# Attention layer and mixture of experts on one core: five of eight experts taken 512 tokens at a time

## The chip, the core and the metric

One core of a Trainium2 chip. The time is the device time of one launch in microseconds (us). TensorE (PE) multiplies, PEld is its weight load, VectorE (DVE), ScalarE (ACT) and GpSimd (POOL) do the rest, SyncE (SP) issues most DMAs.

## The reference

512 tokens x of width 128. First an attention layer over 512 neighbours with 8 heads and a mask (edge type and mask are both `adj`), then, on the layer-normed result, 8 experts of which each token keeps the best two:

```
x = x + gnn(layernorm(x), h_neigh, adj, adj, Wq, bq, Wk, bk, Wv, bv, Wo, bo, E)
xt = layernorm(x)
probs = softmax(xt @ Wr + br);  top_p, top_idx = top_k(probs, 2);  weights = top_p / top_p.sum()
xn = (xt - mean) * rsqrt(var + 1e-5)
xe[e] = xn * ln_g[e] + ln_b[e]
h = gelu(einsum('end,edh->enh', xe, W1) + b1)          # 128 -> 512
y = einsum('enh,ehd->end', h, W2) + b2                 # 512 -> 128
x = x + sum over the two chosen e of weights * y[e]
```

The kernel computes all 8 experts for all tokens and multiplies by a weight that is zero for those not chosen.

## The kernel before, in words

The work is in five engine programs that wait for each other by semaphores; each engine takes its own instructions in program order. The tokens are two halves of 256 (`TOK`), each two tiles of 128.

Attention goes in four units (half, group of four heads). TensorE's loop over n = 0 to 31 (lines 640 to 673) makes masked transposed scores in one of three PSUM banks, ScalarE takes their exponential (line 773), TensorE multiplies the values (`weighted_values`, line 490), and VectorE meanwhile finds the row maxima of later scores (line 914). The output of a unit is evacuated (`output`, line 775), transposed, normalised by VectorE (`normalise`, line 927), and per half transposed, projected (`project`, line 522), added and normed (`second_norms`), transposed again and routed (`route`, `router`, `router_b`). Small results all use one bank, `MISC`; each use waits for the last one to be read (`misc_free`, line 462).

The experts are the loop of lines 676 to 702: 64 chunks, n = 0 to 63, in jobs of four. Job m is the pair (half, expert) = (m // 8, m % 8), chunk c of it is 128 of the 512 hidden rows. `hidden(n)` (line 563) does the first layer on 256 tokens, and needs three matmuls with operands of type fp32r: the weight and the input are each split into a rounded part and the rest of it, and rounded x rounded, rounded x rest and rest x rounded are summed:

```
pe.matmul(b[:, 0:TOK], w[:, 0, :], xe_part[:, z, 0, :], start=True, stop=False)
pe.matmul(b[:, 0:TOK], w[:, 0, :], xe_part[:, z, 1, :], start=False, stop=False)
pe.matmul(b[:, 0:TOK], w[:, 1, :], xe_part[:, z, 0, :], start=False, stop=True)
```

ScalarE applies Gelu with the bias out of three rotating banks (`X_BANK`) into a ring of eight (line 822). `expert_out(n - 4)` (line 578) does the second layer on the chunk of four steps ago: hidden values as the stationary operand, `w2_sb` as the moving one, in plain float32 (each such matmul is two records in the trace), one per tile of 128 tokens, so that tokens are the rows of the result. VectorE multiplies it by the token's weight and adds it to `acc` (`add_expert`, line 1023, two instructions a job).

The splitting is shared out. The weights of the first layer: ScalarE rounds (`w1_rounded`, line 779), GpSimd subtracts (`w1_rest`, line 322), experts 0 to 3 within the attention loop and 4 to 7 in the first experts' jobs. The inputs of an expert: all on VectorE (`expert_in`, line 1007), a scale and shift, a rounding cast and a subtraction, each waiting for the one before. VectorE's order in the stage is written out in lines 1052 to 1077, with routing and norms of the second half threaded in; TensorE's threaded work is in lines 681 to 702. SP sends the row maxima into place (line 243) and behind them the second layer's weights, and stores the result (lines 249 to 257). The last job's second layer is done tile by tile (lines 705 to 712), to store one tile while the other is computed.

## Time and profile before

| | us |
|---|---|
| runs of the kernel | 122.21, 122.88, 123.47 |
| median | 122.88 |
| span of the profiled execution, first to last instruction | 120.1 |
| median less that span (outside of the first and last instruction) | 2.8 |

The span is of one profiled execution, for which no other time is listed. Busy time counts each engine's own instructions; a matmul's end is modelled, so spacing in a dense stretch tells more of its cost than its length does. An activity's length includes a start-up that overlaps the next one of the same engine where the next does not wait for it.

### The profile page before, as it was taken

The numbers are of one execution on the slowest core, as the hardware profiler recorded it, in microseconds if no ns is written. First come the engines' busy times: TensorE is split into PE (matmuls) and PEld (weight loads), VectorE is DVE, ScalarE is ACT, GpSimd is POOL, SyncE is SP. The second block draws the span as 40 slices with busy tenths as digits, with TensorE's granted clock in tenths as the row PEclk, the third lists the DMA queues.
The fourth block names the chain that finished last, engine by engine and source line by source line (L and its number), as shares of the span: only waits on it lengthen the run. The fifth ranks groups of instructions, "written<-read, shape, count | busy, mean of one in ns | idle before, by whom it ended". The sixth has DMA issues, their size and how long they took to land.

```text
span 120.1 us, 2443 instructions
## 1 busy us (share of the span) xinstructions
PE 111.4 (93%) x846; PEld 90.4 (75%) x846; DVE 79.9 (67%) x265; ACT 74.3 (62%) x160; POOL 34.9 (29%) x45
## 2 busy tenths in 40 slices
PE   6649868989999999999999999999999999999992
PEld 2224555657667566766779999999899999999991
DVE  6783998976955887515795866976977555552221
ACT  2323268954898968758689857665635655565540
POOL 5555999932121244004024413902000000000000
PEclk9975699999999999999999999999999999999999
DMA  2999500236032005050000000000000100000001
GB/s 64 298 374 358 224 0 0 26 6 176 4 94 84 3 16 167 0 152 26 0 5 0 0 0 5 3 0 0 5 0 3 44 0 5 0 0 0 5 0 44
DMA packets 8427, 6.58 MB, mean 55 GB/s; under 512 B 629, under 2 KB 6864, under 8 KB 8416
## 3 DMA queue, kind: packets, MB, share of 16 engines
q1 hardware_dynamic: 7312, 5.89, 15.6%
q0 software_dynamic: 160, 0.08, 1.4%
q10 hardware_dynamic: 944, 0.46, 1.3%
q8 instruction: 7, 0.11, 0.4%
q14 instruction: 4, 0.03, 0.1%
HBM read 6.13 MB, written 0.26 MB: 53 GB/s over the span
## 4 chain that ended last, share of the span: by engine, by line
PE 79%; DVE 9%; ACT 4%; DMA 3%; POOL 1%; issue 1%; DVEq 0%; ACTq 0%; POOLq 0%
PE bank L588 22%; PE bank L574 7%; PE bank L575 6%; PE bank L576 6%; PE bank L501 6%; PE bank L446 6%; PE bank L483 6%; PE bank L486 5%; DMA x_sb<-in_x_dram 3%; DVE maskb L903 2%; ACT KA L745 2%; PE bank L400 2%; DVE junk L914 2%; DVE xn L862 2%; PE bank L710 1%; PE bank L391 1%
## 5 line engine op out<-in xcount | busy, mean ns | idle before, releaser
L822 ACT ACTIVATE PT<-bank,cols 128x256 f32<-128x256 f32 x64 | 30.1, 476 | 19.0 <-PE bank L576 19.0
L588 PE MATMUL bank<-w_sb,PT 128*128 128x128 f32 x240 | 36.5, 274 | 0.0
L588 PEld LDWEIGHTS bank<-w_sb,PT 128*128 128x128 f32 x240 | 31.8, 190 | 0.0
L914 DVE CUSTOM_DVE_ANT_0 junk<-bank,maskb 128x512 bf16<-128x512 f32 x32 | 21.6, 696 | 6.1 <-PE bank L446 5.9
L574 PE MATMUL bank<-xe_part,w_part 128*128 128x256 f32 x64 | 23.3, 364 | 0.0
L773 ACT ACTIVATE PT<-bank 128x512 f32<-128x512 f32 x32 | 18.1, 596 | 5.8 <-PE bank L486 5.3
L1033 DVE SCALAR_TENSOR_TENSOR acc<-bank,wexp,acc 128x128 f32<-128x128 f32 x32 | 9.8, 346 | 14.8 <-PE bank L588 14.0
L486 PE MATMUL bank<-QA,KA 96*128 96x256 f32 x64 | 18.2, 377 | 0.0
L575 PE MATMUL bank<-xe_part,w_part 128*128 128x256 f32 x64 | 18.0, 282 | 0.0
L576 PE MATMUL bank<-xe_part,w_part 128*128 128x256 f32 x64 | 18.0, 281 | 0.0
L324 POOL TENSOR_TENSOR w_part<-w_sb,w_part 128x512 fp32r<-128x512 f32 x8 | 10.3, 1292 | 24.5 <-ACT w_part L781 24.5
L446 PE MATMUL bank<-KA,QA 96*128 96x512 f32 x32 | 13.3, 431 | 0.7 <-DVE mx L914 0.5
L486 PEld LDWEIGHTS bank<-QA,KA 96*128 96x128 f32 x64 | 12.5, 196 | 0.9
L574 PEld LDWEIGHTS bank<-xe_part,w_part 128*128 128x128 f32 x64 | 12.2, 191 | 0.9 <-issue 0.4
L483 PE MATMUL bank<-maskT,identb 128*128 128x512 bf16 x32 | 12.4, 388 | 0.0
L575 PEld LDWEIGHTS bank<-xe_part,w_part 128*128 128x128 f32 x64 | 12.3, 192 | 0.0
L576 PEld LDWEIGHTS bank<-xe_part,w_part 128*128 128x128 f32 x64 | 12.1, 189 | 0.0
L1018 DVE TENSOR_TENSOR xe_part<-xe,xe_part 128x256 fp32r<-128x256 f32 x16 | 8.9, 553 | 0.5
L501 PE MATMUL bank<-PT,Va 128*32 128x256 f32 x128 | 8.6, 385 | 0.0
L446 PEld LDWEIGHTS bank<-KA,QA 96*128 96x128 f32 x32 | 5.9, 188 | 2.6 <-DVE mx L914 1.2
L1015 DVE TENSOR_SCALAR xe<-xn2T,cols 128x256 f32<-128x256 f32 x16 | 6.6, 410 | 1.1 <-ACT xn2T L785 0.7
L483 PEld LDWEIGHTS bank<-maskT,identb 128*128 128x128 bf16 x32 | 3.2, 101 | 5.2 <-issue 3.4
(147 smaller groups left out, 155.8 us busy)
## 6 DMA issues: line engine op xcount, KB each, us to landing
w_sb<-in_L_ffn_W_dram SPq DMA_DIRECT2D x16, 256.0 KB, 4.5
adj_sb<-in_adj_dram SPq DMA_DIRECT2D x2, 512.0 KB, 5.3
hn_sb<-in_L_gnn_h_neigh_dram ACTq DMA_DIRECT2D x1, 256.0 KB, 3.9
x_sb<-in_x_dram SPq DMA_DIRECT2D x1, 128.0 KB, 3.2
x_sb<-in_x_dram ACTq DMA_DIRECT2D x1, 128.0 KB, 3.7
out_dram<-acc SPq DMA_DIRECT2D x1, 128.0 KB, 1.8
out_dram<-acc SPq DMA_DIRECT2D x2, 64.0 KB, 1.5
w_sb<-in_L_gnn_Wk_dram SPq DMA_DIRECT2D x1, 64.0 KB, 3.6
```

Of the source, the lines that this page charges most:

```text
L324: pool.tensor_tensor(w1_part[:, e, 1, :], w1_sb[:, e, :], w1_part[:, e, 0, :].bitcast(F32), ALU.subtract).then_inc(w1part_ready, 1)
L446: pe.matmul(bank[S_BANK[n % 2]][:], QA[:, G * g + j, t * P:(t + 1) * P], KA[:, G * g + j, :], start=True, stop=True).then_inc(s_done, 1)
L483: pe.matmul(b[:], identb[:], maskT[:, 2 * ip:2 * ip + 2, half * TOK:(half + 1) * TOK], start=True, stop=False)
L486: last = pe.matmul(b[:, k * TOK:(k + 1) * TOK], KA[:, head, i * P:(i + 1) * P], QA[:, head, half * TOK:(half + 1) * TOK], start=False, sto ...
L501: last = pe.matmul(bank[O_BANK[u % 2]][HEAD_ROWS * j:HEAD_ROWS * (j + 1), 0:TOK], Va[:, i, G * g + j, :], PT[:, (G * q + j) % NP_RING, k * ...
L574: pe.matmul(b[:, 0:TOK], w[:, 0, :], xe_part[:, z, 0, :], start=True, stop=False)
L575: pe.matmul(b[:, 0:TOK], w[:, 0, :], xe_part[:, z, 1, :], start=False, stop=False)
L576: pe.matmul(b[:, 0:TOK], w[:, 1, :], xe_part[:, z, 0, :], start=False, stop=True).then_inc(f1_done, 1)
L588: last = pe.matmul(bank[S_BANK[m % 2]][:, t * P:(t + 1) * P], hid[:, n % NH_RING, t * P:(t + 1) * P], w2_sb[:, e, c, :], start=(c == 0 and ...
L773: act.activation(PT[:, n % NP_RING, :], bank[X_BANK[n % len(X_BANK)]][:], ACT.Exp).then_inc(exp_done, 1)
L822: act.activation(hid[:, n % NH_RING, :], bank[X_BANK[(NU * NX_U + n) % len(X_BANK)]][:, 0:TOK], ACT.Gelu, bias=cols[:, C_B1 + n % HALF_E:C ...
L914: dve.tensor_tensor_reduce(out=junk[:, n % 2, :], in0=bank[S_BANK[n % 2]][:], in1=maskb[:, unit[u][0] * HT + t, :], scale=1.0, scalar=-3e3 ...
```

## The change

Experts 0 to 2 (`NA` = 3) stay as they were, in halves: jobs 0 to 2 are the first half's, jobs 8 to 10 the second's. Experts 3 to 7 (`NB` = 5) become jobs 3 to 7 in between, with all 512 tokens at once. There are 11 jobs and 44 chunks. In a full job `hidden` has three matmuls of 512 columns, and the second layer is transposed: the weight is stationary, the hidden values move, features are the rows of the result. Both operands are split for it as in the first layer, three matmuls of 512 columns. The hidden values' parts have a ring of four (`NSPLIT`); of even chunks ScalarE rounds and GpSimd subtracts, of odd chunks VectorE does both. The second-layer weights of the five are rounded by ScalarE and their rests taken by GpSimd. An expert's input is scaled and shifted by ScalarE into one buffer (`xf`) and split by VectorE. The result is multiplied by routing weights that run along the columns: SP broadcasts each expert's row of `wexpT` to 128 partitions. VectorE multiplies (`weigh`), GpSimd adds the product to the transposed sum `accT` (`add_weighted`); after chunk 38 TensorE transposes the sum back, and VectorE adds it to both halves of `acc` (`fold`).

Work of the second half's attention, norms and routing is moved ahead, to chunks 0 to 9 (the first before chunk 0), and its weights' transposition to chunk 19; the bank of weights and bias is now `W_BANK`, not `MISC`. VectorE routes before the second input. ScalarE loads the Gelu table by a small Gelu and then evacuates the last unit, before the first chunk's Gelu. Buffers are laid over earlier ones (`pick_q`, `pick_k`, `q_part`, `k_part`, `adj_sb`, `q_area`, `k_area`, `w1_sb`, `hn_sb`, `xn1`, `xn1T`, `msgT`). GpSimd takes the weight rests 4, then second-layer 1, then 5, then second-layer 2 behind its `egap` of the first half.

```diff
 # SyncE
                 if b == G:
-                    for e in (2 * u, 2 * u + 1):
-                        sp.dma_start(w2_sb[:, e, :, :], W2[e].rearrange("(c p) d -> p c d", p=P)).then_inc(in_w2[e], 16)
+                    if u >= 2:
+                        sp.wait_ge(w1part_ready, 2 * (u - 1))
+                    for e in W2_ORDER[2 * u:2 * u + 2]:
+                        sp.dma_start(w2_raw[e], W2[e].rearrange("(c p) d -> p c d", p=P)).then_inc(in_w2[e], 16)
+            for half in range(NHALF):
+                sp.wait_ge(wexpT_ready, half + 1)
+                for i in range(NB):
+                    sp.dma_start(wbc[i][:, half * TOK:(half + 1) * TOK],
+                                 wexpT[NA + i:NA + i + 1, half, :].unsqueeze(1).broadcast_to([1, P, TOK])).then_inc(in_wbc[i], 16)
...
 # GpSimd
                 if half == 0:
-                    for e in range(NE // 2, NE):
-                        w1_rest(e)
+                    w1_rest(NE // 2)
+                    w2_rest(1)
+                    w1_rest(NE // 2 + 1)
+                    w2_rest(2)
+                else:
+                    w1_rest(NE // 2 + 2)
...
+            def hidden_rest(n):
+                pool.wait_ge(hi_act_ready, 2 * (n // FC - NA) + n % FC // 2 + 1)
+                s = (n - FC * NA) % NSPLIT
+                pool.tensor_tensor(hid_part[:, s, 1, :], hid[:, n % NH_RING, :], hid_part[:, s, 0, :].bitcast(F32),
+                                   ALU.subtract).then_inc(lo_pool_ready, 1)
...
+            for m in range(NA, NE):
+                hidden_rest(FC * m)
+                if m == NA:
+                    w1_rest(NE - 1)
+                elif m - NA < NB - 2:
+                    w2_rest(m - NA + 2)
+                hidden_rest(FC * m + 2)
+                if m >= NA + 2:
+                    add_weighted(m - 1)
+            add_weighted(NE - 1)
...
 # TensorE, expert_out
+                if is_full(m):
+                    i, k, s = m - NA, c // 2, (n - FC * NA) % NSPLIT
+                    if c == 0:
+                        pe.wait_ge(w2part_ready, i + 1)
+                    if c % 2 == 0:
+                        pe.wait_ge(lo_pool_ready, 2 * i + k + 1)
+                    else:
+                        pe.wait_ge(lo_dve_ready, 2 * i + k + 1)
+                    w, h = w2_part[i][:, :, c * P:(c + 1) * P], hid_part[:, s, :, :]
+                    pe.matmul(y[:], w[:, 0, :], h[:, 0, :], start=(c == 0), stop=False)
+                    pe.matmul(y[:], w[:, 0, :], h[:, 1, :], start=False, stop=False)
+                    last = pe.matmul(y[:], w[:, 1, :], h[:, 0, :], start=False, stop=(c == FC - 1))
...
 # TensorE, hidden and the order of the stage
+                pe.matmul(b, w[:, 0, :], x[:, 0, :], start=True, stop=False)
+                pe.matmul(b, w[:, 0, :], x[:, 1, :], start=False, stop=False)
+                pe.matmul(b, w[:, 1, :], x[:, 0, :], start=False, stop=True).then_inc(f1_done, 1)
...
+                if n == 31:
+                    transpose_output(2)
...
+                if n == 0:
+                    weighted_values(NU * NIP - 1)
                 if n == 1:
-                    weighted_values(NU * NIP - 1)
-                if n == 2:
-                    transpose_output(2)
+                    transpose_output(3)
+                if n == 3:
+                    transpose_normalised(1)
+                if n == 4:
+                    project(1)
                 if n == 5:
-                    transpose_output(3)
+                    transpose_weights(0)
                 if n == 7:
-                    transpose_weights(0)
+                    output_bias(0)
+                if n == 8:
+                    transpose_xn2(1)
                 if n == 9:
-                    output_bias(0)
-                if n == 12:
-                    transpose_normalised(1)
-                if n == 14:
-                    project(1)
-                if n == 20:
-                    transpose_xn2(1)
+                    route(1)
+                if n == 19:
+                    transpose_weights(1)
                 if n == 22:
-                    route(1)
-                if n == 27:
-                    transpose_weights(1)
-                if n == 29:
                     output_bias(1)
+                if n == FC * (NE + 1) + 2:
+                    transpose_sum()
...
 # ScalarE, experts' loop
                 if n == 0:
                     act.wait_ge(cols_ready, 1)
+                    act.activation(scrap[:], warm[:, 0:1], ACT.Gelu)
+                    output(NU - 1)
...
+                if is_full(m) and c % 2 == 0:
+                    act.wait_ge(hid_ready, n + 1)
+                    s = n - FC * NA
+                    if s >= NSPLIT:
+                        act.wait_ge(f2_done, n - NSPLIT + 1)
+                    act.activation(hid_part[:, s % NSPLIT, 0, :], hid[:, n % NH_RING, :], ACT.Copy).then_inc(hi_act_ready, 1)
+                if c == FC - 1 and NA <= m + 2 < NE and m + 2 > NA:
+                    expert_in_full(m + 2)
...
 # VectorE
+            def expert_in_full(m):
+                dve.wait_ge(xf_ready, m - NA + 1)
+                if m >= NA + 2:
+                    dve.wait_ge(f1_done, FC * (m - 1))
+                dve.tensor_copy(xf_part[:, m % 2, 0, :], xf).then_inc(xhi_ready, 1)
+                dve.wait_ge(xhi_ready, m - NA + 1)
+                dve.tensor_tensor(xf_part[:, m % 2, 1, :], xf, xf_part[:, m % 2, 0, :].bitcast(F32), ALU.subtract).then_inc(xe_ready, 1)
+            def hidden_split(n):
...
+                dve.wait_ge(hid_ready, n + 1)
+                if s >= NSPLIT:
+                    dve.wait_ge(f2_done, n - NSPLIT + 1)
...
+                dve.tensor_copy(h[:, 0, :], hid[:, n % NH_RING, :]).then_inc(hi_dve_ready, 1)
+                dve.wait_ge(hi_dve_ready, s // 2 + 1)
+                dve.tensor_tensor(h[:, 1, :], hid[:, n % NH_RING, :], h[:, 0, :].bitcast(F32), ALU.subtract).then_inc(lo_dve_ready, 1)
...
 # VectorE, the order of the stage
             second_norms_b(0)
             expert_in(0)
+            router(0)
+            normalise(2)
             expert_in(1)
-            router(0)
+            normalise(3)
+            router_b(0)
+            second_norms(1)
             expert_in(2)
+            second_norms_b(1)
             start_sum(0)
+            add_expert(0)
+            expert_in_full(NA)
+            router(1)
+            add_expert(1)
+            for m in range(NA, NE):
+                n = FC * m
+                if m + 1 < NE:
+                    expert_in_full(m + 1)
+                else:
+                    expert_in(NE)
+                hidden_split(n + 1)
+                if m == NA:
+                    add_expert(m - 1)
+                else:
+                    weigh(m - 1)
+                hidden_split(n + 3)
+                if m == NA:
+                    router_b(1)
+                if m == NA + 2:
+                    start_sum(1)
+            expert_in(NE + 1)
+            weigh(NE - 1)
+            expert_in(NE + 2)
+            add_expert(NE)
+            for half in range(NHALF):
+                fold(half)
+            for m in range(NE + 1, NJOBS):
                 add_expert(m)
```

## Rows read from the trace of the kernel before

**Rows 1.** The page: TensorE's busy share, and the chain's shares by engine.

```profile
PE 111.4 (93%) x846; PEld 90.4 (75%) x846; DVE 79.9 (67%) x265; ACT 74.3 (62%) x160; POOL 34.9 (29%) x45
...
PE 79%; DVE 9%; ACT 4%; DMA 3%; POOL 1%; issue 1%; DVEq 0%; ACTq 0%; POOLq 0%
```

**Rows 2.** Busy time of each engine by stretch: us, busy (instructions), clock, DMA.

```profile
22.00:55.00 33.00, 32.43 (x243) 22.17 (x245) 22.77 (x80) 25.18 (x56) 8.80 (x12) 1.00 0.28 68
...
92.00:108.00 16.00, 16.00 (x142) 16.00 (x141) 9.14 (x27) 9.48 (x21) 0.00 (x0) 1.00 0.03 10
...
sum 57.20, PE 57.03 PEld 55.18 DVE 35.60 ACT 35.47 POOL 8.31; mean PE 14.26 PEld 13.80 DVE 8.90 ACT 8.87 POOL 2.08
```

**Rows 3.** TensorE in order of time: start us, us, engine, line, what.

```profile
71.38 0.36 PE L574 MATMUL bank<-xe_part,w_part 128*128 128x256 f32 x1
...
72.40 0.36 PE L574 MATMUL bank<-xe_part,w_part 128*128 128x256 f32 x1
...
110.11 0.36 PE L574 MATMUL bank<-xe_part,w_part 128*128 128x256 f32 x1
...
110.54 0.61 PE L588 MATMUL bank<-w_sb,PT 128*128 128x128 f32 x4
...
110.91 0.36 PE L574 MATMUL bank<-xe_part,w_part 128*128 128x256 f32 x1
```

**Rows 4.** The chain that ended last, attention stage: start us, us, what.

```profile
46.53 0.24 PE bank L486 x2
...
46.77 0.23 PE bank L446
```

**Rows 5.** The same chain at 85 us, and ScalarE's timeline at 61 us.

```profile
85.36 0.48 ACT PT L822
...
61.43 1.28 ACT L822 ACT_TABLE_LOAD   x1
```

**Rows 6.** Groups of instructions by shape: busy us, mean ns | idle before.

```profile
L822 ACT ACTIVATE PT<-bank,cols 128x256 f32<-128x256 f32 x64 | 30.1, 476 | 19.0 <-PE bank L576 19.0
...
L734 ACT ACTIVATE k_part<-bank,cols 128x512 fp32r<-128x512 f32 x1 | 0.7, 687 | 1.8 <-PE bank L400 1.8
...
L781 ACT ACTIVATE w_part<-w_sb 128x512 fp32r<-128x512 f32 x8 | 5.0, 628 | 0.0
...
L777 ACT ACTIVATE O_sb<-bank 128x256 f32<-128x256 f32 x4 | 1.5, 386 | 1.1 <-PE bank L501 1.1
...
L324 POOL TENSOR_TENSOR w_part<-w_sb,w_part 128x512 fp32r<-128x512 f32 x8 | 10.3, 1292 | 24.5 <-ACT w_part L781 24.5
...
L1017 DVE CAST xe_part<-xe 128x256 fp32r<-128x256 f32 x16 | 4.7, 295 | 0.6
...
L1018 DVE TENSOR_TENSOR xe_part<-xe,xe_part 128x256 fp32r<-128x256 f32 x16 | 8.9, 553 | 0.5
...
L943 DVE TENSOR_TENSOR x<-bank,xb 128x256 f32<-128x256 f32 x2 | 0.8, 424 | 3.7 <-PE bank L525 2.5 <-issue 1.1
...
L925 DVE TENSOR_TENSOR nmax_part<-nmax,nmax_part 128x8 fp32r<-128x8 f32 x3 | 0.5, 167 | 0.1
```

**Rows 7.** VectorE in order of time, 67 to 73 us.

```profile
67.28 1.51 DVE L1018 TENSOR_TENSOR xe_part<-xe,xe_part 128x256 fp32r<-128x256 f32 x1
...
71.42 0.29 DVE L1017 CAST xe_part<-xe 128x256 fp32r<-128x256 f32 x1
...
71.75 1.38 DVE L1018 TENSOR_TENSOR xe_part<-xe,xe_part 128x256 fp32r<-128x256 f32 x1
```

**Rows 8.** GpSimd in order of time, in the same stretch and at 18 us.

```profile
17.81 3.84 POOL L309 TENSOR_SCALAR maskb<-adj_sb 128x512 bf16<-128x512 int32 x2
...
67.23 1.28 POOL L324 TENSOR_TENSOR w_part<-w_sb,w_part 128x512 fp32r<-128x512 f32 x1 [1.15 <-ACT w_part L781]
...
71.49 1.36 POOL L324 TENSOR_TENSOR w_part<-w_sb,w_part 128x512 fp32r<-128x512 f32 x1 [2.98 <-ACT w_part L781]
```

**Rows 9.** VectorE at 20.6 us.

```profile
20.61 0.17 DVE L925 TENSOR_TENSOR nmax_part<-nmax,nmax_part 128x4 fp32r<-128x4 f32 x1
```

223 lines of the change are left out of this document (153 added, 70 removed).

## The prediction

> **What bounds the kernel now.** I read the page's busy shares and chain first [rows 1]: TensorE is busy 93% of the span, and it stands for 79% of the chain that ended last, so I asked in which stretch it can be made shorter. The table by stretches [rows 2] answers: the four stretches of the experts' stage, 60.6 to 117.8 us, sum to 57.2 us with TensorE busy 57.0, and the clock is the full one (2.4 GHz); between 92 and 108 us VectorE works 57% and GpSimd not at all. Then TensorE's timeline there [rows 3]: one chunk (three matmuls of 256 columns for the first layer, four records of float32 matmuls for the second) starts at 110.11, its second-layer part starts at 110.54, the next chunk at 110.91. A chunk is 0.80 us, some 0.36 of it first layer and 0.44 second layer. 64 such chunks are 51.2 of the 57.2 us; the rest is the odd work that is threaded in (transposes, projections, router, biases, one block of weighted values). So TensorE bounds the stage, and nothing else is near it. The question for the change is whether that stays so.
>
> **The change, TensorE's part.** Five experts no longer take two jobs of 4 chunks each (8 x 0.80 = 6.40 us) but one job of 4 chunks with 6 matmuls of 512 columns each. What such a matmul costs in a dense stretch is shown by the attention stage [rows 4]: a score matmul of 512 columns with the same operand type takes 0.23 us of the chain, two of 256 columns 0.24. I take 0.235: 24 x 0.235 = 5.64 us an expert. Saved: 5 x (6.40 - 5.64) = 3.8 us. The Trainium skill (TensorE: Matmul & The Clock Gate, section "Back-to-back issue gap") gives columns over 2.4 GHz plus 2.5 ns, 0.216 us for 512 columns; no row here is that short, and by it the estimate would be 24 x 0.216 = 5.2 us an expert and a gain 2.2 us larger. I stay with the rows.
> Added on TensorE: four transposes of the kept sum. Two transposes threaded into the stage lengthen a chunk from 0.80 to 1.02 us (71.38 to 72.40, where line 517's are inside) [rows 3], so four are about 0.45 us. Transposing, projecting and routing of the second half are only moved ahead; they cost what they did. Gone: the 0.5 us in which TensorE waited for the second half's router weights, seen as a ScalarE activation of 0.48 in a chain that is otherwise TensorE's [rows 5]; after the change ten chunks instead of five lie between the second routing and the transposes of its weights. Added: ScalarE loads its table and evacuates the last weighted values before the first Gelu, and TensorE's transpose of the result now comes after only two chunks. The load starts at 61.43 and takes 1.28 [rows 5], the evacuation behind it 0.39 [rows 6], so O is there at 63.3, when TensorE would have been ready at about 62.9: 0.4 to 0.5 us. ScalarE gets five more roundings of 0.63 us in the attention stage, where it is three quarters busy (25.2 of 33 us) [rows 2] and has three banks to run ahead in: I put them at 0, up to 1 us if each catches it late.
> TensorE alone: 120.1 - 3.8 + 0.45 - 0.5 + 0.5 = 116.7 us span.
>
> **The change, the other engines.** Per full job, from 256 to 512 elements [rows 6]:
> ScalarE: four Gelus, two copies (0.63 each, line 781's form) and one scale-and-shift. A Gelu on 256 takes 0.476; the form with bias on 512 takes 0.687 (line 734), so 5 x 0.69 + 2 x 0.63 = 4.7 us of 5.64. It stays under TensorE.
> VectorE: a subtraction on 8 elements takes 0.167, all start-up; a cast on 256 takes 0.295, so 0.42 on 512; a subtraction on 256 takes 0.553 in the mean, but that holds two long ones (below): without them (8.9 - 2.9) / 14 = 0.43, so 0.69 on 512. A pair with its wait is 1.15 us. Three pairs (the inputs of the next expert, two hidden chunks) and one product with the routing weight out of PSUM (0.424 on 256, so 0.69): 4.15 us of 5.64. Alone, it fits too.
> GpSimd: two subtractions for hidden chunks and one more that is a weight's rest or an addition to the sum (one job has both): 1.28 each [rows 6], 3.8 to 5.1 us of 5.64. Alone, it fits.
> But VectorE and GpSimd are not alone. At 67.28 VectorE starts the subtraction that usually takes 0.43 and needs 1.51; at 71.75 the same needs 1.38 [rows 7]. Both times GpSimd is inside a 128x512 subtraction, from 67.23 for 1.28 and from 71.49 for 1.36 [rows 8], and VectorE ends 0.28 us behind GpSimd's end (68.79 against 68.51, 73.13 against 72.85). That is a full wait and then the whole pass over 256 elements, not a slowdown shared by both. GpSimd's 1.36 instead of 1.28 is the one that began while VectorE's cast of 71.42 ran, so a cast seems to hold GpSimd too. In the kernel before this happens twice, with slack. After it, the two engines do the splitting of everything in turns: GpSimd's subtractions are exactly this form, and each VectorE pair is a cast and a subtraction.
>
> **What that costs.** From the first chunk of the first full job (hidden chunk 12) to the first chunk of the last job but one (hidden chunk 36), TensorE needs 4 x (0.705 + 0.44) + 16 x 1.41 + 4 x (0.36 + 0.705) = 31.4 us and 0.9 for transposes and bias threaded in: 32.3. In the same stretch GpSimd has 16 subtractions (10 hidden, weights 7, 3 and 4, 3 sums): 16 x 1.28 = 20.5. VectorE has 4 input pairs, 10 hidden pairs, and two half-size inputs: 14 x 1.15 + 2 x 1.15 = 18.4, of which I count 17.5 as two of the half-size instructions are short; and 6.1 that needs no second SBUF operand (5 products, one sum of an expert, the second half's router weights 1.6, a start of the sum). If everything took turns: 44 us. Off that: some 3 us of the third kind lies under GpSimd, and a blocked instruction has its 0.14 us of start-up behind it when it gets through (0.28 of 0.42), about 20 times, 2.8 us. That leaves 38. Following it chunk by chunk gives the same or more: VectorE finishes the input of job 5 about 2 us late, job 6 about 1 to 3 late, job 7 and 8 about 1.5 late each, because the order written for VectorE puts a hidden pair, a product that waits for TensorE's end of the job, and a further hidden pair between two inputs. Bounds: 0 excess if collisions fall into slack, 9 us if every GpSimd subtraction stops a VectorE instruction that TensorE waits for. I take 38 - 32.3 = 5.7 us.
> At the stage's start there is a second place. GpSimd now runs four weight subtractions in a row from about 60.2 to 65.5 (4 x 1.28; all their rounded parts are ready, and the router is moved one input forward). VectorE's input of expert 1 is three instructions that each find GpSimd inside one; it ends near 65.8 instead of 63.0. The normalisation of the last heads stands behind it on VectorE, and TensorE transposes its result in program order after chunk 3, where it would be at 64.4; it goes on at 66.6. Cost 2.2 us, between 0 (no block) and 3.5 (the router's small operations blocked also). Queued behind: ScalarE's evacuation, the projection, the second norms; nothing of these is late by more than the same 2 us.
> Span after: 116.7 + 5.7 + 2.2 = 124.6 us. The runs shown have a median of 122.88 against the profiled span of 120.1: 2.8 us lie around the span. Forecast 124.6 + 2.8 = 127.4; since the count of blocks is more likely over- than understated by following it, I say **127.0 us**, 3.4% slower.
> The rest of the new waits: the five broadcasts of routing weights go through the SP queue after the last nmaxT transfers, so they stop nothing else; ScalarE copies the second half's weights only behind its scale-and-shift of job 6, which waits for VectorE's input of job 5. If that is late, the first product on VectorE waits for the transfer too, 1 to 2 us, once. It is in the upper end, not in the sum.
>
> **A rule beside the rows.** The rows show the block of a subtraction by a subtraction and only hint at the cast. The Trainium skill (SBUF — State Buffer, section "Who interferes with whom") says that a cast between SBUF tensors that uses VectorE's two-port mode, as well as an instruction with two SBUF inputs against a GpSimd one that reads SBUF, shuts the other engine out for its whole length. By that rule the 38 us stand; if casts were free of it, some 6 us of casts would slide under GpSimd, which is the third case below.
>
> **Rivals.**
> (1) The port doesn't decide: faster. Each hidden chunk has about four chunks, 5.6 us, between its Gelu and its use, inputs nearly a job, and a wait of 1.3 us now and then fits in. For: a small VectorE subtraction at 20.61 took no more than its usual 0.17 while GpSimd was inside a 128x512 operation from 17.81 to 21.65 [rows 9, 8], so not every GpSimd operation blocks. Against: that one is of another form, and both that are of this form did. It decides as soon as blocked time per full job stays under 5.64 - 4.15 = 1.5 us, one block. Span 116.7, time 119.5.
> (2) Only subtractions collide: casts run beside GpSimd. Then the stage is 20.5 + 14 x 0.69 = 30 us of port work, below TensorE's 32.3, with stalls of some 2 us where two collisions meet an input, and 1.4 at the start: 116.7 + 3.4 = 120.1, time 122.9: no change.
> (3) As forecast, and the chain weights, broadcast, first product, hidden pair is late as well, or ScalarE's waits for free split buffers (4 of them) hold the Gelus: 3 us more, 130 us.
>
> **How the numbers follow.** Forecast 0.50, (1) 0.25, (2) 0.13, (3) 0.12. Faster by over 1% is (1): 0.25; within 1%, about what a measurement of this kernel can tell from no change, is (2): 0.13; slower by over 1% is the forecast and (3): 0.62. The range for 8 in 10 must take in most of (1), so 119 to 131; that of the likeliest case alone is 124.5 to 129.5, from 3 us of stage excess to 8.
>
> **What would show it.** TensorE's 512-column matmuls at 0.235 each, 24 a job; full jobs 7 to 8 us apart instead of 5.64, TensorE's gaps ahead of the first chunk of a job and released by VectorE's input subtraction; VectorE subtractions on 512 elements with a usual 0.69 and a mean well above 1; GpSimd's above 1.28; TensorE idle about 2 us before the transposes of line 517's kind. I am wrong if VectorE's mean on that form stays near 0.7, if the full jobs come 5.7 us apart, or if the time is below 122.

## The result and the profile after

The changed kernel takes 133.94 us (median of 4 runs, 132.83 to 134.84) against 122.54 (4 runs, 122.07 to 123.47) on the same chip: ratio 1.0905, interval 1.0818 to 1.0992. It is slower, as forecast, but by 9% and not by 3.4%, and it lies 3 us above the range. Times in this document are medians of all runs of a kernel, while the ratios and their intervals leave out runs in a slower state of the chip, those over 1.5% above the fastest of the same kernel. The profiled execution took 133.26 us with a span of 131.2. I read its page first, as before.

The page of the changed kernel: busy shares, then the slices (each 3.3 us) of TensorE, VectorE, clock and DMA, the chain's shares by engine, and two lines of the DMA issues.

```profile
PE 113.8 (87%) x690; PEld 83.0 (63%) x690; DVE 97.9 (75%) x252; ACT 80.8 (62%) x161; POOL 61.6 (47%) x64
...
PE   6679598899999999999669999767995969789992
...
DVE  6784999759658792466989599997039999999542
...
PEclk9999999999999999999999999995589999999999
DMA  2999200550320230500001888887878887200011
...
PE 44%; DVE 31%; issue 10%; DMA 7%; ACT 4%; POOL 1%; DVEq 0%; ACTq 0%; POOLq 0%
...
adj_sb<-wexpT SPq DMA_DIRECT2D x8, 128.0 KB, 12.7
...
wbc_last<-wexpT SPq DMA_DIRECT2D x2, 128.0 KB, 15.7
```

Three things are new against [rows 1] and [rows 2]. TensorE falls from 93% to 87% of a longer span, and from 79% to 44% of the chain that ended last, of which VectorE now has 31%; VectorE's slices are mostly nines behind 69 us, where [rows 2] had 57%, with a hole of a 0 and a 3 near 95 us; and the DMA slices, 0.03 in the same row of before, stand at 0.8 from 72 to 112 us. The last two lines tell whose transfers they are: ten broadcasts of one row of routing weights, 128 KB each, that land 12.7 and 15.7 us after their issue. The two slices from 88.6 to 95 us have half the clock.

Next TensorE's gaps. Its timeline, with the gaps in brackets and who ended them; first the two at the stage's start, then the larger ones of the full jobs.

```profile
63.40 0.44 PE L589 MATMUL bank<-ident,O_sb 128*128 128x128 f32 x2 [0.17 <-ACT O_sb L888]
66.59 0.44 PE L596 MATMUL bank<-ident,o_nat 128*128 128x128 f32 x2 [2.05 <-DVE o_nat L1078]
...
88.87 0.47 PE L633 MATMUL bank<-ident,wexp 128*8 128x128 f32 x2 [1.55 <-DVE wexp L1140]
...
89.93 0.80 PE L660 MATMUL bank<-k_area,w_part 128*128 128x512 f32 x1 [0.59 <-DVE k_area L1169]
90.53 0.63 PE L661 MATMUL bank<-k_area,w_part 128*128 128x512 f32 x1
90.95 0.63 PE L662 MATMUL bank<-k_area,w_part 128*128 128x512 f32 x1
...
100.06 0.51 PE L683 MATMUL bank<-q_area,pick_k 128*128 128x512 f32 x1 [1.44 <-DVE q_area L1180]
...
108.23 0.50 PE L660 MATMUL bank<-k_area,w_part 128*128 128x512 f32 x1 [1.30 <-DVE k_area L1169]
...
115.10 0.39 PE L660 MATMUL bank<-xe_part,w_part 128*128 128x256 f32 x1 [1.05 <-DVE xe_part L1161]
```

Every large gap is ended by VectorE: by the input subtraction (the k_area and xe_part lines), by the subtraction for a hidden chunk (q_area), by the heads' normalisation (o_nat) and once by the router (wexp). L660 opens a chunk, so its lines give the full jobs: chunk 20 starts at 89.93, chunk 28 at 108.23. In the two lines behind 89.93 the starts lie 0.42 us apart for 512 columns, where [rows 4] have 0.23: that is the lower of the two clocks, 1.2 GHz.

VectorE in the same stretch answers to [rows 7], and GpSimd to [rows 8]. VectorE's timeline:

```profile
61.88 1.27 DVE L1158 TENSOR_SCALAR xe<-xn2T,cols 128x256 f32<-128x256 f32 x1
63.18 1.25 DVE L1160 CAST xe_part<-xe 128x256 fp32r<-128x256 f32 x1
64.46 1.37 DVE L1161 TENSOR_TENSOR xe_part<-xe,xe_part 128x256 fp32r<-128x256 f32 x1
...
77.05 1.26 DVE L1167 CAST k_area<-msgT 128x512 fp32r<-128x512 f32 x1
78.34 1.67 DVE L1169 TENSOR_TENSOR k_area<-msgT,k_area 128x512 fp32r<-128x512 f32 x1
79.94 1.51 DVE L1178 CAST q_area<-PT 128x512 fp32r<-128x512 f32 x1
81.48 1.67 DVE L1180 TENSOR_TENSOR q_area<-PT,q_area 128x512 fp32r<-128x512 f32 x1
...
86.61 1.08 DVE L1134 TENSOR_TENSOR wtop<-wtop,egap 128x2 f32<-128x2 f32 x1
...
97.28 0.69 DVE L1187 TENSOR_TENSOR hn_sb<-bank,adj_sb 128x512 f32<-128x512 f32 x1 [6.34 <-DMA adj_sb<-wexpT]
```

GpSimd's timeline:

```profile
61.72 1.28 POOL L373 TENSOR_TENSOR pick_k<-w_sb,pick_k 128x512 fp32r<-128x512 f32 x1
62.95 1.33 POOL L368 TENSOR_TENSOR w_part<-w_sb,w_part 128x512 fp32r<-128x512 f32 x1
64.24 1.31 POOL L373 TENSOR_TENSOR q_part<-w_sb,q_part 128x512 fp32r<-128x512 f32 x1
...
86.37 1.30 POOL L398 TENSOR_TENSOR q_area<-PT,q_area 128x512 fp32r<-128x512 f32 x1 [0.63 <-ACT q_area L962]
```

Each of the three VectorE instructions from 61.88 on ends just after a GpSimd one does (63.15 after 63.00, 64.43 after 64.28, 65.83 after 65.55). A cast of 256 elements, 0.295 in [rows 6], takes 1.25. So casts are stopped too. At 86.61 an instruction on two elements per partition takes 1.08 us, because GpSimd starts a subtraction at 86.37 and ends it at 87.67. And at 97.28 VectorE has stood idle for 6.34 us: the first product with the routing weights waits for its broadcast. All that is behind it in VectorE's order stands too, first of all the pair for a hidden chunk that TensorE needs.

### The profile page after: what moved, and what is told of

It reads as the page before. It is cut to its first block, busy times and chain, and to the rows that moved or that the text cites. A ratio compares the mean times of both kernels' runs of the same rounds, so it can differ in the third digit from the quotient of the medians.

```text
span 131.2 us, 2142 instructions
## 1 busy us (share of the span) xinstructions
PE 113.8 (87%) x690; PEld 83.0 (63%) x690; DVE 97.9 (75%) x252; ACT 80.8 (62%) x161; POOL 61.6 (47%) x64
## 4 chain that ended last, share of the span: by engine, by line
PE 44%; DVE 31%; issue 10%; DMA 7%; ACT 4%; POOL 1%; DVEq 0%; ACTq 0%; POOLq 0%
PE bank L525 5%; PE bank L562 5%; PE bank L565 5%; DMA adj_sb<-wexpT 5%; PE bank L580 5%; PE bank L689 4%; DVE q_area L1178 3%; DVE k_area L1167 3%; DVE q_area L1180 3%; DMA x_sb<-in_x_dram 2%; DVE k_area L1169 2%; PE bank L660 2%; DVE xe L1158 2%; DVE maskb L1045 2%; ACT k_area L856 2%
## 5 line engine op out<-in xcount | busy, mean ns | idle before, releaser
L955 ACT ACTIVATE PT<-bank,cols 128x256 f32<-128x256 f32 (+1 forms) x44 | 24.8, 569 | 18.2 <-PE bank L662 18.1
L398 POOL TENSOR_TENSOR q_area<-PT,q_area 128x512 fp32r<-128x512 f32 x10 | 14.7, 1471 | 9.1 <-ACT q_area L962 8.9
L565 PE MATMUL bank<-q_area,k_area 96*128 96x256 f32 x64 | 18.2, 377 | 0.0
L525 PE MATMUL bank<-k_area,q_area 96*128 96x512 f32 x32 | 13.3, 432 | 0.7 <-DVE mx L1056 0.5
L565 PEld LDWEIGHTS bank<-q_area,k_area 96*128 96x128 f32 x64 | 12.5, 195 | 0.9
L1180 DVE TENSOR_TENSOR q_area<-PT,q_area 128x512 fp32r<-128x512 f32 x10 | 12.8, 1276 | 0.3
L689 PE MATMUL bank<-w_sb,PT 128*128 128x128 f32 x80 | 12.1, 274 | 0.0
L660 PE MATMUL bank<-k_area,w_part 128*128 128x512 f32 x20 | 9.5, 477 | 2.0 <-DVE k_area L1169 1.9
L689 PEld LDWEIGHTS bank<-w_sb,PT 128*128 128x128 f32 x80 | 10.9, 190 | 0.3
L660 PE MATMUL bank<-xe_part,w_part 128*128 128x256 f32 x24 | 8.5, 353 | 1.2 <-DVE xe_part L1161 1.1
L661 PE MATMUL bank<-k_area,w_part 128*128 128x512 f32 x20 | 8.4, 422 | 0.0
L662 PE MATMUL bank<-k_area,w_part 128*128 128x512 f32 x20 | 8.4, 419 | 0.0
## 6 DMA issues: line engine op xcount, KB each, us to landing
adj_sb<-wexpT SPq DMA_DIRECT2D x8, 128.0 KB, 12.7
wbc_last<-wexpT SPq DMA_DIRECT2D x2, 128.0 KB, 15.7
```

Of the source, the lines that this page charges most:

```text
L398: pool.tensor_tensor(hid_part[:, s, 1, :], hid[:, n % NH_RING, :], hid_part[:, s, 0, :].bitcast(F32), ALU.subtract).then_inc(lo_pool_ready, 1)
L525: pe.matmul(bank[S_BANK[n % 2]][:], QA[:, G * g + j, t * P:(t + 1) * P], KA[:, G * g + j, :], start=True, stop=True).then_inc(s_done, 1)
L565: last = pe.matmul(b[:, k * TOK:(k + 1) * TOK], KA[:, head, i * P:(i + 1) * P], QA[:, head, half * TOK:(half + 1) * TOK], start=False, sto ...
L660: pe.matmul(b, w[:, 0, :], x[:, 0, :], start=True, stop=False)
L689: last = pe.matmul(y[:, t * P:(t + 1) * P], hid[:, n % NH_RING, t * P:(t + 1) * P], w2_sb[:, e, c, :], start=(c == 0 and t == 0), stop=(c ...
L955: act.activation(hid[:, n % NH_RING, 0:width], bank[X_BANK[(NU * NX_U + n) % len(X_BANK)]][:, 0:width], ACT.Gelu, bias=cols[:, C_B1 + FC * ...
```

## The experiments

All ratios are against the kernel before, on the same chip. I read each trace by the start of three chunks: chunk 12 opens the full stage, chunk 36 the last job but one. The forecast was that TensorE alone needs 32.3 us between them.

```
kernel            chunk 12   12 to 36   36 to end   span    median us
after              75.36      44.6        11.3      131.2    133.94
a1_no_broadcast    77.87      40.0        11.2      129.1    130.55
a2_pool_small      73.54      40.2        11.2      124.9    127.26
a3_both            73.46      32.3        11.2      116.9    120.14
a4_start           73.39      44.2        11.2      128.8    132.3
b2_narrow          73.43      32.3        11.1      116.8    118.7
b3_bounce          75.30      43.0        11.3      129.6    131.49
b5_dve_hidden      74.35      35.8        11.2      121.3    123.92
c1_act_rounds3     75.31      36.3        11.3      122.9    125.36
c2_dve_adds        74.46      36.0        11.2      121.7    124.08
```

**Which of the two, GpSimd's work or the broadcasts.** Four kernels leave out the one, the other, both, or only the part of GpSimd's work at the stage's start.

a1_no_broadcast takes out the ten transfers and the wait for them:

```diff
-            for half in range(NHALF):
-                sp.wait_ge(wexpT_ready, half + 1)
-                for i in range(NB):
-                    sp.dma_start(wbc[i][:, half * TOK:(half + 1) * TOK],
...
-                dve.wait_ge(in_wbc[i], 16 * NHALF)
```

> The changed kernel without the ten broadcasts of routing weights; the products take other data (the mask's bits), wait for nothing but their bank, and the result leaves the weighting of experts 3 to 7 out. Theory A (the port between VectorE and GpSimd is the main loss, the broadcast sits on top of it): VectorE's 6.3 us of waiting at 91 us go, but TensorE still is at the half clock in that stretch and late splits follow, so 3 to 5 us of the 8.6 us of span above what I forecast for the full stage and its start come back: 129 to 131 us. Theory B (the broadcast is the main loss, the port is a nuisance): all of the wait and more comes back, 126 us or less, near the kernel before.

It took 130.55 us (ratio 1.058, 1.048 to 1.069). The full stage is 40.0 us instead of 44.6. Its span is less of a witness: the profiled execution, at 131.25 us the longest of the four, loses 1.1 us to a lower clock before 22 us (0.83 of full from 10 to 20 us), where the edit touches nothing, and 1.4 us more behind the 2.05 us wait at the stage's start (0.67 from 66 to 70 us, where the changed kernel has 1.00 behind the same wait). So it reaches chunk 12 late by 2.5 us. Behind chunk 12 its clock is 1.00, and every gap of TensorE's there is ended by VectorE, none by GpSimd.

a2_pool_small keeps the transfers and shortens GpSimd's subtractions and additions of the stage to 8 columns:

```diff
-                pool.tensor_tensor(hid_part[:, s, 1, :], hid[:, n % NH_RING, :], hid_part[:, s, 0, :].bitcast(F32),
+                pool.tensor_tensor(hid_part[:, s, 1, 0:8], hid[:, n % NH_RING, 0:8], hid_part[:, s, 0, 0:8].bitcast(F32),
...
-                pool.tensor_tensor(accT, accT, weighted[m % 2], ALU.add).then_inc(sumT_ready, 1)
+                pool.tensor_tensor(accT[:, 0:8], accT[:, 0:8], weighted[m % 2][:, 0:8], ALU.add).then_inc(sumT_ready, 1)
```

> The changed kernel with GpSimd's work in the stage cut to 8 columns of 512: the weight rests of first-layer experts 4 to 7 and second-layer experts 4 to 7, the rests of even hidden chunks and the additions to the sum (TensorE reads rounded parts in place of the rests, so the number of matmuls is the same, and the result leaves these rests and most of the sum out). Broadcasts stay. Theory A' (both causes overlap: the transfers queue until about 94 us whatever the port does): the start gains 2 us, but the first product still waits until 94 to 95 us, so about 131 to 132 us. Theory A alone (port only): 2 us at the start and 6 or more in the stage, 125 us or less.

It took 127.26 us (1.042, 1.034 to 1.05), between the two figures expected: the expectation counted the jobs behind chunk 24 as too long, by some 5 us, and so is no test of a theory. What counts is its trace. The groups by shape, VectorE, 74 to 118 us:

```profile
L1183 DVE TENSOR_TENSOR q_area<-PT,q_area 128x512 fp32r<-128x512 f32 x10 | 6.9, 693 | 0.3
L1181 DVE CAST q_area<-PT 128x512 fp32r<-128x512 f32 x10 | 4.2, 422 | 0.5 <-ACT PT L958 0.5
```

and its waits:

```profile
DVE hn_sb L1190 <- DMA adj_sb<-wexpT: 10.1, 1, 10.1
...
PEld bank L686 <- DVE q_area L1183: 6.4, 1, 6.4
```

Without GpSimd's long instructions, VectorE's pair costs 0.42 and 0.69, the forecast's durations. But the wait for the transfer is 10.1 us now, since VectorE comes to it earlier, and TensorE loses 5.95 us behind it. When TensorE goes on at 95.89, the windows view has this:

```profile
95.80:100.00 4.20, 4.11 (x10) 3.29 (x11) 3.40 (x8) 1.51 (x2) 0.31 (x1) 0.53 0.81 27
```

The seventh column is the granted clock, 0.53: nearly all of these 4.2 us are at 1.2 GHz, and they follow on the 5.95 us without a matmul. The whole stage is 7.9 us longer than TensorE's 32.3: 5.95 of wait, and 4.2 x 0.47 = 2.0 for the clock (a1's 40.0 hold no such part).

a3_both has both edits.

> Both edits at once: no broadcasts, and GpSimd's work in the stage cut to 8 columns. If these two are all that is lost, TensorE alone bounds it and the arithmetic of the matmuls holds: span 116.7, time 119 to 120.5 us, 2 to 3% faster than the kernel before. If ScalarE's chain, VectorE's own load or the 512-column matmuls are a third cause, it stays above 122 us.

It took 120.14 us (0.979, 0.970 to 0.989), its span is 116.9, its clock 1.000, and no gap of TensorE's in the full stage is worth naming. The forecast for TensorE alone was 116.7.

a4_start shortens only the four weight subtractions of 60 to 65 us.

> The changed kernel with only the four rests in a row at the stage's start cut to 8 columns (first-layer experts 4 and 5, second-layer 4 and 5; TensorE reads rounded parts in their place). Theory A: VectorE's input of expert 1 is no longer stopped three times, TensorE's wait of 2.05 us ahead of the transposes of line 596 goes, and the rest of the stage moves forward by the same 2 us: 131.5 to 132.5 us. Rival: the wait is set by something else (ScalarE's table load and evacuation) and at most 0.5 us come back, or the 2 us are absorbed by the later broadcast wait: 133.5 or more.

It took 132.3 us (1.082, 1.073 to 1.091); chunk 12 starts at 73.39 instead of 75.36, and the 2 us are kept to the end of the span (128.8). So the collision at the start costs 2.0 us, as foretold (2.2).

What follows: GpSimd's work alone costs 1.9 us at the start and 7.8 in the full stage (a1 against a3: 40.0 - 32.3); the broadcasts alone 7.9 (a2 against a3). Together the stage loses 12.3, not 15.7: the two share 3.4 us, since a VectorE that is late anyway waits less for the transfer (6.34 us instead of 10.1). By the ratios (of 122.1 us) it is 9.6 us for the first, 7.6 for the second and 13.6 for both.

**Why the broadcasts are slow: bytes, packets or issue.** b2_narrow is a2_pool_small with ten broadcasts of 8 columns, as many transfers to as many partitions:

```diff
-                    sp.dma_start(wbc[i][:, half * TOK:(half + 1) * TOK],
-                                 wexpT[NA + i:NA + i + 1, half, :].unsqueeze(1).broadcast_to([1, P, TOK])).then_inc(in_wbc[i], 16)
+                    dst = wbc_last[:] if i == NT else wbc[i]
+                    sp.dma_start(dst[:, half * TOK:half * TOK + 8],
+                                 wexpT[NA + i:NA + i + 1, half, 0:8].unsqueeze(1).broadcast_to([1, P, 8])).then_inc(in_wbc[i], 16)
```

> As a2 (GpSimd's work cut to 8 columns), with the ten broadcasts there but each only 8 of 256 columns wide (32 bytes to each of 128 partitions instead of 1 KB; the products take other data, and leave the weighting out). If a broadcast is slow by its bytes, all read from one partition: the first product no longer waits more than 2 us, and the time is that of a3, 120 to 121 us. If it is slow by its 128 packets, or by the time SP takes to issue it, nothing changes: 127 us as a2.

It took 118.7 us (0.967, 0.961 to 0.974), chunk for chunk the trace of a3_both. Its DMA issues:

```profile
adj_sb<-wexpT SPq DMA_DIRECT2D x8, 4.0 KB, 2.5
```

So neither the number of transfers nor that of the partitions they reach is what costs, but the bytes that each takes out of its one row. b3_bounce then moves all the bytes, but reads them from DRAM: the eight rows are written there once per half (8 KB), and the broadcasts start from that copy. It computes the whole result. It also routes the second half one hidden pair earlier.

```diff
+        wrows = nc.dram_tensor("wrows", (NE, NHALF, TOK), F32, kind="Internal").ap()
...
+                sp.dma_start(wrows[:, half, :], wexpT[:, half, :]).then_inc(wrow_out, 16)
+                sp.wait_ge(wrow_out, 16 * (half + 1))
...
-                                 wexpT[NA + i:NA + i + 1, half, :].unsqueeze(1).broadcast_to([1, P, TOK])).then_inc(in_wbc[i], 16)
+                                 wrows[NA + i, half, :].partition_broadcast(P)).then_inc(in_wbc[i], 16)
```

> The changed kernel with its broadcasts repaired, everything computed: the routing weights of a half go to memory outside of the core in one transfer and are read back 128 times from there, and the second half's router weights are taken on VectorE one hidden pair earlier and copied out by ScalarE after chunk 18 ahead of its scale-and-shift. If the broadcast's cost beside the port is the 3.4 us that a1 gave back: 130 to 131 us, VectorE's wait for the transfer under 1 us. If the port is all that counts: 133.5. If a second wait stood behind the broadcast: below 128.

It took 131.49 us (1.070, 1.061 to 1.078). Its DMA issues:

```profile
adj_sb<-wrows SPq DMA_DIRECT2D x8, 128.0 KB, 3.1
```

The same 128 KB now land in 3.1 us, not 12.7, and from the row's being ready to the first product are 4.3 us instead of 6.3, the writing to DRAM included. VectorE's wait for them is 2.0 us instead of 6.34 (I had expected under 1). The stage is 43.0 us, only 1.5 better than the changed kernel's and 3.0 above a1_no_broadcast's. What stays is GpSimd's work, with a gap of 2.15 us at 87.68, where TensorE waits for the routing weights (three of the router's small instructions in front of them were stopped, 0.63, 1.01 and 1.15 us long), the 2.0 us of wait, and a lower clock that a1_no_broadcast doesn't have (0.63 of full from 88 to 92 us, 0.61 from 112 to 116).

The same bytes from DRAM are fast, so the slow part is the source. That it is the one partition, and not SBUF as such, is borne out by a store of the changed kernel that reads all 128 partitions of `acc`:

```profile
out_dram<-acc SPq DMA_DIRECT2D x1, 128.0 KB, 1.8
```

(Its destination is DRAM; a broadcast from a row that lies spread over several partitions was not tried. Too few DMA engines at work is not the reason either: their mean share is 0.83 below.) How fast one partition is read tells the changed kernel's windows view (the last two columns are the DMA engines' share and GB/s):

```profile
72.00:90.00 18.00, 15.02 (x87) 11.90 (x86) 16.20 (x36) 12.82 (x23) 10.81 (x8) 0.97 0.83 32
```

32 GB/s are 4.1 us for 128 KB, one transfer behind the other. The Trainium skill (SBUF — State Buffer, section "Door 1: The DMA port swizzle (why `[64,N]` ≈ `[32,N]`)") says that partitions 0 to 3 reach a single port, of about 27 GB/s; by it, as an estimate, 128 KB would take 4.9 us. The trace agrees in kind and nearly in size: its 32 GB/s are a fifth more, and 4.1 us is what is used here.

**What in GpSimd's work stops VectorE.** b1_before_load is the kernel before with 16 subtractions added to GpSimd's program where it is idle, from 83.4 us on, that write a buffer which nothing reads later. c3_before_fill writes the same buffer with fills instead, which read nothing:

```diff
+            for k in range(16):
+                step(pool.tensor_tensor(probe[:, k % 2, :], w1_sb[:, k % NE, :], w1_sb[:, (k + 1) % NE, :], ALU.subtract))
...
-                step(pool.tensor_tensor(probe[:, k % 2, :], w1_sb[:, k % NE, :], w1_sb[:, (k + 1) % NE, :], ALU.subtract))
+                step(pool.memset(probe, float(k)))
```

> The kernel before, with 16 subtractions of 128x512 added on GpSimd behind its last own work at 83 us; nobody waits for them (they write into a buffer that is dead by then), so the result is the same. Port theory: from 83 to 105 us VectorE's scale-and-shift (0.41), cast (0.29) and subtraction (0.43) of an expert's input are each stopped for up to 1.28 us, while its operations with an operand in PSUM (0.35 for a tile's sum, line 1033's form) stay as they are. An input then takes 4 to 5 us where a job lasts 3.2; three inputs of lead carry most of it, so 0 to 3 us more: 122 to 125 us. Rival (the long subtractions of the kernel before were something else, or the casts are free): only the subtraction gets long, and the time stays within 0.5 us.

> b1 with fills (memset of 1024 elements a partition, about 1.1 us each) in place of the 16 subtractions on GpSimd: the same kind of load, but it reads nothing from SBUF. If a subtraction on VectorE is stopped only by a GpSimd instruction that reads: VectorE's subtractions stay at 0.43 from 83 us on, its casts and scale-and-shifts are stopped for up to 1.1 us, and the time is 123 to 128 us, below b1's 131.9. If any GpSimd instruction stops them all: subtractions of 1.2 to 1.5 us and 129 us or more.

With the subtractions it took 131.89 us (1.074, 1.066 to 1.082), well over what I expected; with the fills 126.8 (1.027, 1.017 to 1.037), inside it. VectorE's timeline with the subtractions:

```profile
83.46 1.35 DVE L1020 CAST xe_part<-xe 128x256 fp32r<-128x256 f32 x1
84.84 1.48 DVE L1021 TENSOR_TENSOR xe_part<-xe,xe_part 128x256 fp32r<-128x256 f32 x1
86.24 1.22 DVE L993 TENSOR_SCALAR dgap<-egap 128x2 f32<-128x2 f32 x1
87.50 0.17 DVE L994 RECIPROCAL wtop<-dgap 128x2 f32<-128x2 f32 x1
87.69 1.11 DVE L995 TENSOR_TENSOR wtop<-wtop,egap 128x2 f32<-128x2 f32 x1
88.84 1.31 DVE L998 TENSOR_SCALAR wfirst<-expert_no,top_no,wtop 128x8 f32<-128x8 f32 x1
```

and with the fills:

```profile
88.68 1.00 DVE L1020 CAST xe_part<-xe 128x256 fp32r<-128x256 f32 x1
89.72 0.43 DVE L1021 TENSOR_TENSOR xe_part<-xe,xe_part 128x256 fp32r<-128x256 f32 x1
90.06 0.61 DVE L1036 SCALAR_TENSOR_TENSOR acc<-bank,wexp,acc 128x128 f32<-128x128 f32 x2
90.70 1.02 DVE L1018 TENSOR_SCALAR xe<-xn2T,cols 128x256 f32<-128x256 f32 x1
```

Against a GpSimd instruction that reads and writes SBUF, a cast, a scale-and-shift or an operation on two SBUF operands stops when it meets one, whatever its size. (Right behind a stopped one the next can get through: two of the router's kept their 0.28.) Against one that only writes, the cast and the scale-and-shift stop (1.00 and 1.02, a fill's length) and the subtraction of two SBUF operands keeps its 0.43. What has at most one large SBUF operand and comes out of PSUM, like line 1036's, is free of both (0.61 for two). That is the rule of the Trainium skill (SBUF — State Buffer, section "Who interferes with whom") which the prediction weighed: a second SBUF input goes through the shared read port, and casts and scalings in the two-port mode take the whole pair. Both traces agree with it. One row of before does not fit: the two-operand subtraction of [rows 9] kept its 0.17 beside a GpSimd instruction that reads SBUF, and no run here tells why.

The surprise of b1_before_load is where its time goes. Its waits:

```profile
PEld bank L554 <- DVE wexp L1001: 7.3, 1, 7.3
```

Most of the 7.3 us in which TensorE waits for the routing weights are the router's small instructions, 0.16 to 0.29 us each in the kernel before, five of them now over 1.1; then the clock falls (0.50 of full from 92 to 100 us). I had counted large instructions alone.

**Can the 512-column form be had without the loss.** b5_dve_hidden is b3_bounce with most of GpSimd's work taken out of the stage (two weight subtractions and the additions to the sum stay): five of the weights' subtractions are made in the attention stage, and VectorE subtracts for all hidden chunks, while ScalarE goes on rounding every other one. It computes the whole result.

```diff
-    W1_AT, W2_AT = {5: 6, 7: 7}, {9: 3, 10: 4}
+    W1_AT, W2_AT = {}, {9: 3, 10: 4}
...
-                hidden_rest(FC * m)
...
+                hidden_split(n)
                 hidden_split(n + 1)
+                hidden_split(n + 2)
```

> b3, and GpSimd relieved, everything computed: the rests of first-layer weights 4 to 7 and second-layer weight of the second full expert are taken in the attention stage, where VectorE's long instructions read PSUM, and the rests of even hidden chunks are taken by VectorE (0.69 each) instead of GpSimd (1.28). GpSimd keeps 3 weight rests and 4 additions in the experts' stage. VectorE then has 1.15 + 2 x 0.70 + 2 x 1.15 + 0.69 = 5.5 us of the 5.64 of a full job, and one stop a job: periods of 6 to 6.8 us and a span of 120 to 123, time 123 to 126 us, no better than the kernel before. If it is the number of waits rather than the port: 130 us as b3.

It took 123.92 us (1.009, 1.001 to 1.018), clock 1.000: 10 us better than the changed kernel, and about the kernel before. Its stage is 35.8 us, still 3.5 over TensorE's. Four of VectorE's 512-column subtractions still take 1.66 us instead of 0.69, three of them beside the additions to the sum that stayed on GpSimd (1.40 each, at 94.55, 100.98 and 106.99).

c1_act_rounds3 moves one more rounding per job to ScalarE, and two weight subtractions behind the first products; c2_dve_adds moves the additions to VectorE too, so that GpSimd has only those two left.

```diff
-                if is_full(m) and c % 2 == 0:
+                if is_full(m) and c < 3:
...
-                if m >= NA + 2:
-                    add_weighted(m - 1)
...
+                    if m > NA + 1:
+                        add_up(m - 1)
```

> b5, and ScalarE rounds three of the four hidden chunks of a full job instead of two (VectorE casts one, and subtracts in all four), everything computed; GpSimd's last two weight rests come behind the first products instead of at the start of the full jobs. VectorE's load falls by 0.43 to 5.1 us of 5.64, ScalarE's rises to 5.4. If VectorE with one stop a job is what holds b5 at 6.2 us a job, this gives 5.7 to 6 and 120.5 to 122 us, at or just below the kernel before. If ScalarE's chain of waits takes over: 124 us or more.

> c1, and the additions to the sum are on VectorE (0.69) instead of GpSimd (1.40), so that after the first products GpSimd has two weight rests left and nothing else; everything computed. An addition on GpSimd made the subtraction beside it 1.66 instead of 0.69, a loss of 0.97 on VectorE; on VectorE it is 0.62 at the spacing of the trace. So 0.3 us a job less, 1 us in all: 119.5 to 121 us. If stops don't matter any more and VectorE's load does: the same as c1 or up to 1 us more.

They took 125.36 (1.021, 1.014 to 1.028) and 124.08 us (1.015, 1.010 to 1.020): no better than b5_dve_hidden. Both lie 3 us above what I expected. c1_act_rounds3 lands where its rival stood (ScalarE's waits take over, 124 us or more), but its trace doesn't bear that out: the three gaps of TensorE's in its full stage (1.08, 0.81 and 0.37 us) are all ended by VectorE. In both kernels VectorE reaches the first product earlier than its weights arrive. One of the waits of c2_dve_adds:

```profile
DVE hn_sb L1187 <- DMA adj_sb<-wrows: 2.6, 1, 2.6
```

And behind it VectorE has nothing left to catch up with, as its windows view shows (the third pair of numbers is VectorE's):

```profile
100.00:111.00 11.00, 10.73 (x52) 8.54 (x53) 10.72 (x21) 6.55 (x11) 0.00 (x0) 1.00 0.01 1
```

GpSimd does nothing there, no instruction is stopped, and VectorE is busy for 10.72 of 11.0 us, as TensorE is (10.73). By its unstopped durations a full job asks VectorE for one cast and four subtractions for hidden chunks, the input's pair, a product and an addition: 0.42 + 4 x 0.69 + 1.11 + 0.69 + 0.69 = 5.7 us, as long as TensorE's 5.64. So with GpSimd's work taken out, VectorE is as full as TensorE, and what it once loses stays lost. Of the 3.8 us that the stage of c2_dve_adds is over a3_both's, 1.6 are between chunks 20 and 24, with the wait for the weights, and 1.3 between 24 and 28, where the second of GpSimd's two remaining subtractions stops a cast (1.53 us). No version tried that computes the whole result beats the kernel before.

## Why the prediction came out as it did

*Direction, and TensorE alone.* Right. The forecast of 116.7 us of span for TensorE alone stands against 116.9 in a3_both, and 32.3 for the stage against 32.26. The chain of the changed kernel has its full-speed matmuls of 512 columns at 0.23, and the evacuation behind the table load costs 0.17 where I had put 0.4 to 0.5.

*The start.* Right in mechanism and size: four GpSimd subtractions in a row, each stopping one instruction of the input, TensorE idle for 2.05 us and going on at 66.59, foretold for 66.6; a4_start gives 2.0 back.

*The port in the full stage.* Right in mechanism, too small in size. The term was 38 - 32.3 = 5.7 us; measured, by a1_no_broadcast against a3_both, it is 7.8, inside the bounds of 0 and 9. VectorE's subtraction on 512 elements, in the changed kernel's groups by shape from 75 to 120 us:

```profile
L1180 DVE TENSOR_TENSOR q_area<-PT,q_area 128x512 fp32r<-128x512 f32 x10 | 12.8, 1276 | 0.3
...
L1169 DVE TENSOR_TENSOR k_area<-msgT,k_area 128x512 fp32r<-128x512 f32 x5 | 5.4, 1090 | 0.2
```

1.28 and 1.09 against 0.69 alone, the "mean well above 1" that was named as the sign. The last two full jobs of the changed kernel come 7.1 and 6.9 us apart, as foretold (7 to 8), and by a1_no_broadcast the jobs that start at chunks 28 and 32 are late by 1.7 and 1.3 us more, where I had said about 1.5 each; the one at chunk 24 is not late by anything more, where I had said 1 to 3.

What was mis-sized is the lateness at chunk 20: 4.15 us in the changed kernel and in a1_no_broadcast alike (14.57 us behind chunk 12, against 10.42 in a3_both), where I had put about 2. Between 77.05 and 86.3 us six casts and subtractions are stopped, 5.3 us longer in all than when free, and behind them one small instruction of the second router (1.08 instead of 0.16, at 86.61). The sum had filed the router's 1.6 us under work "that needs no second SBUF operand", but `wtop<-wtop,egap` has two. The estimate counted 20 savings of 0.14 us for start-up but not one small instruction made long. So the routing weights come late, and TensorE waits 1.55 us for them and 0.59 for the input behind.

In the changed kernel the clock is at half behind this gap (0.57 of full from 88 to 96 us). That is no part of the 7.8, as the same gap in a1_no_broadcast shows:

```profile
91.37 0.38 PE L626 MATMUL bank<-ident,wexp 128*8 128x128 f32 x2 [1.57 <-DVE wexp L1133]
...
92.78 0.39 PE L654 MATMUL bank<-k_area,w_part 128*128 128x512 f32 x1
93.01 0.40 PE L655 MATMUL bank<-k_area,w_part 128*128 128x512 f32 x1
```

The starts lie 0.23 us apart, and the granted clock is 1.00. Nor did the half clock set the end in the changed kernel: having lost 2.7 us by it up to chunk 23, TensorE still had to wait 1.44 us, until 100.06, for the pair that stood behind the transfer.

*The broadcasts.* This is the step that failed: "the first product on VectorE waits for the transfer too, 1 to 2 us, once. It is in the upper end, not in the sum." It waits 6.34 us, and the broadcasts cost 4.5 us on top of the port's loss (44.6 against 40.0) and 7.9 by themselves. I asked which queue they go through and what they stop there, and found nothing, rightly; I didn't ask how long ten broadcasts of 128 KB take. I quoted no row that prices such a transfer, and gave the wait a size where it should have had an upper bound. The chain weights, broadcast, product is written out in the changed kernel's chain of work:

```profile
90.63 0.36 ACT wexpT L900
...
91.01 6.24 DMA adj_sb<-wexpT
...
97.89 0.43 DVE q_area L1178
```

The first link of it was seen: ScalarE copies the second half's weights at 90.63, behind its scale-and-shift, which had waited 2.91 us for VectorE's input. That is rival (3), "the chain weights, broadcast, first product, hidden pair is late as well", with 3 us on top of the forecast; it is what happened, at 4.5 us, and it had 0.12 of the chances. Its time, 130 us, is short as well, by those 1.5 us and by the port's term.

*The sum.* From 124.6 of span to 131.2 are 6.6 us: 2.1 in the port's term, 4.5 in the transfers'. The start is 0.2 to 0.3 less than said, TensorE alone 0.2 more.

*The other rivals.* (1), that the port doesn't decide, is excluded by a1_no_broadcast against a3_both. (2), that casts run beside GpSimd, is excluded by the 1.25 us at 63.18 and by both kernels with load added.

*What stays open.* How the 4.15 us at chunk 20 divide between the stopped pairs and the stopped router was not separated: no run kept GpSimd's subtractions away from the router alone. Why the subtraction of [rows 9] ran free is open, and so is why the clock fell behind a gap in one execution and not behind an equal one in another. Nor was a version tried in which the second half's weights come soon enough for c2_dve_adds.

## What to carry to other kernels

Work that is cheap for the bound engine can be dear for the ones that feed it: here 3.8 us saved on TensorE put five jobs' splitting on VectorE and GpSimd, which take turns at one port, so that their times add up instead of running side by side. Add the two engines' times for casts, scalings and two-operand subtractions in SBUF, and count a small instruction under a long GpSimd one at the long one's price. And a transfer that no row of the profile prices needs an upper bound from its bytes and from how many partitions it reads; here a row to be spread over all partitions was better read from DRAM (4.3 us from the ready row to its use, the writing included, against 6.3).

## What the runs showed of the hardware

A broadcast of one SBUF row over 128 partitions, 128 KB, takes about 4.1 us (by the 32 GB/s of 72 to 90 us), and the next one queues behind it, so that ten keep the DMA slices at 0.7 to 0.8 for 40 us. From DRAM the same lands in 3.1 us; with 4 KB instead of 128 it lands in 2.5 from SBUF. A store of 128 KB out of 128 partitions lands in 1.8.

A VectorE instruction on two elements per partition that meets a GpSimd subtraction takes up to 1.22 us instead of 0.16 (b1_before_load; 1.08 in the changed kernel); a reciprocal between two of them, with a single SBUF operand, keeps its 0.17.

TensorE's clock was at 1.2 GHz after waits of 7.1 us (b1_before_load), 5.95 us (a2_pool_small, where it cost 2.0 us more) and 3.14 us (a4_start). Behind shorter gaps it was now the one, now the other. After 2.05 us at the stage's start the changed kernel went on at 1.00 of the clock and a1_no_broadcast at 0.67. After 1.55 and 0.59 us close together the changed kernel had 0.57, while a1_no_broadcast after 1.57 and 0.68 and a4_start after 1.55 and 0.68 had 1.00. In b5_dve_hidden, whose longest gap in the stage is 0.82 us, it stayed at 2.4 GHz throughout.
